# Five places for the raw first weights of the routed experts, in a graph layer with a mixture of experts

## What was changed

Raw chunks 0 to 2 of a routed expert keep their three places; chunks 3 and 4 land in the space of the node rows (`x_space`), which is free by then, and chunk 5 in the place of chunk 3. A turn of SyncE's loop orders chunks 0 to 4 of the next group first, then four chunks of this group's second weights, then chunk 5 and the last two chunks of second weights (for a group of several tiles in the other order). Chunk 5 waits until chunk 3 of the same expert has been split. The shared expert goes on with three places.

```diff
--- before.py
+++ after.py
@@ -1173,12 +1173,18 @@
     w1_lo = sb("w1_lo", [128, KD, FF], F32R, weights)
     w2 = sb("w2", [128, KF, D], F32, weights)
 
-    def first_part(c):
-        return nc.scalar.copy(w1_hi[:, c, :], w1_in_rows[:, c % RAW, :])
-
-    def second_part(c):
-        return nc.vector.tensor_tensor(w1_lo[:, c, :], w1_in_rows[:, c % RAW, :], w1_hi[:, c, :].bitcast(F32),
-                                       ALU.subtract)
+    def raw(c, shared=False):
+
+        if shared or c in EARLY:
+            return w1_in_rows[:, c % RAW, :]
+        at = (c - RAW) % 2 * FF
+        return x_space[:, at:at + FF]
+
+    def first_part(c, shared=False):
+        return nc.scalar.copy(w1_hi[:, c, :], raw(c, shared))
+
+    def second_part(c, shared=False):
+        return nc.vector.tensor_tensor(w1_lo[:, c, :], raw(c, shared), w1_hi[:, c, :].bitcast(F32), ALU.subtract)
 
 
     with stage(nc) as (ff, sem):
@@ -1267,15 +1273,23 @@
             def _(sp):
 
 
-                def load_w1(e, g):
-                    for c in range(KD):
-                        sp.wait_ge(w1_ok, g * KD + c + 1 - RAW)
+                def load_w1(e, g, chunks):
+
+                    for c in chunks:
+                        if c == KD - 1:
+                            sp.wait_ge(w1_ok, g * KD + RAW + 1)
+                        elif isinstance(g, int):
+                            sp.wait_ge(w1_ok, g * KD)
+                            if c in LATE:
+                                sp.wait_ge(xgT_lo_ok, 2 * SHARED)
+                        else:
+                            sp.wait_ge(w1_ok, g * KD - KD + (KD if c == RAW else c + 1))
                         sp.sem_inc(go_sp, 1)
-                        sp.dma_start(w1_in_rows[:, c % RAW, :], fc1_w[bass.ds(e, 1), c * 128:(c + 1) * 128, :]
+                        sp.dma_start(raw(c), fc1_w[bass.ds(e, 1), c * 128:(c + 1) * 128, :]
                                      .rearrange("o p n -> (o p) n")).then_inc(w1_in[c], 16)
 
-                def load_w2(e, before):
-                    for c in range(KD):
+                def load_w2(e, before, chunks=range(KD)):
+                    for c in chunks:
                         sp.wait_ge(w2_used, before * KD + c + 1)
                         sp.sem_inc(go_sp, 1)
                         sp.dma_start(w2[:, 2 * c:2 * c + 2, :], fc2_w[bass.ds(e, 1), c * 256:(c + 1) * 256, :]
@@ -1326,19 +1340,21 @@
                 sp.wait_ge(total_out, 32)
                 sp.wait_ge(token_out, 48)
                 groups = sp.value_load(last_group[0:1, 0:1], min_val=TOP, max_val=X)
-                load_w1(row_of(group_expert, 1, X - 1), 1)
+                load_w1(row_of(group_expert, 1, X - 1), 1, range(KD))
 
                 with sp.Fori(1, groups) as g:
                     e, before = row_of(group_expert, g, X - 1), row_of(group_before, g, MAXT - 1)
                     e_next, before_next = row_of(group_expert, g + 1, X - 1), row_of(group_before, g + 1, MAXT - 1)
 
 
+                    load_w1(e_next, g + 1, range(KD - 1))
+                    load_w2(e, before, range(KD - 2))
                     with sp.If(before_next - before == 1):
-                        load_w1(e_next, g + 1)
-                        load_w2(e, before)
+                        load_w1(e_next, g + 1, (KD - 1,))
+                        load_w2(e, before, (KD - 2, KD - 1))
                     with sp.Else():
-                        load_w2(e, before)
-                        load_w1(e_next, g + 1)
+                        load_w2(e, before, (KD - 2, KD - 1))
+                        load_w1(e_next, g + 1, (KD - 1,))
                 load_w2(row_of(group_expert, groups, X - 1), row_of(group_before, groups, MAXT - 1))
 
             @block.gpsimd
@@ -1619,7 +1635,7 @@
                         act.wait_ge(w1_in[c], 16)
                         if c >= RAW:
                             act.wait_ge(w1_ok, c + 1 - RAW)
-                        first_part(c).then_inc(w1_hi_ok, 1)
+                        first_part(c, True).then_inc(w1_hi_ok, 1)
 
                 def step(j, again):
                     if not isinstance(j, int):
@@ -1890,7 +1906,7 @@
                 def shared_parts(slices):
                     for c in slices:
                         dve.wait_ge(w1_hi_ok, c + 1)
-                        second_part(c).then_inc(w1_ok, 1)
+                        second_part(c, True).then_inc(w1_ok, 1)
 
                 rows_and_first()
                 shared_parts(EARLY)
```

## The computation

```python
scores = xf @ gate_w + gate_b                       # 625 tokens, 16 experts
scores = scores.at[:, :1].set(NEG_INF)              # expert 0 is shared
topv, topi = jax.lax.top_k(softmax(scores), 3)
h = einsum('td,edh->eth', xf, fc1_w) + fc1_b        # 768 -> 1536
h = layernorm(gelu(h)) * ln_w + ln_b
y = einsum('eth,ehd->etd', h, fc2_w) + fc2_b        # 1536 -> 768
out = einsum('te,etd->td', combine, y)
```

## Baseline

| | |
|---|---|
| time, median of 3 runs | 2151.44 us (2147.01 to 2153.61) |
| the profiled execution, its own time | 2147.21 us |
| its span in the trace | 2145.6 us |
| TensorE multiplies busy | 1791.8 us, 84% |
| VectorE, ScalarE, GpSimd busy | 63%, 39%, 40% |
| raw first weights, loads | 96 of 768 KB, median 6.1 us to landing |
| second weights, loads | 96 of 768 KB, median 5.3 us to landing |

### Its profile

The page is one execution under the profiler, slowest core; times in us unless marked ns, Lnnn a source line. Parts: engine busy times, 40 slices in busy tenths (PEclk is TensorE's granted clock), DMA queues, the critical chain, the costliest instruction groups (busy, mean ns, idle before and its releaser), DMA issues. The chain is left out here.

```text
span 2145.6 us, 35571 instructions
## 1 busy us (share of the span) xinstructions
PE 1791.8 (84%) x8050; PEld 1307.0 (61%) x8051; DVE 1356.1 (63%) x1791; ACT 833.0 (39%) x1837; POOL 856.1 (40%) x887
## 2 busy tenths in 40 slices
PE   0458979999937588999993669999999999999998
PEld 0335557777737555777772356766777666667665
DVE  7986768888859633555552576474625676556652
ACT  0551046777635402333331132244423344344431
POOL 3790025666612100665562236434343333334332
PEclk9999989999968799999996869999999999999999
DMA  9400013111153120221112070366732698747853
GB/s 299 127 1 4 1 55 70 42 42 42 37 141 94 42 84 25 46 40 40 40 40 67 1 259 10 87 227 200 227 127 73 206 311 296 236 150 242 290 194 101
DMA packets 105000, 247.49 MB, mean 115 GB/s; under 512 B 37472, under 2 KB 38230, under 8 KB 104197
## 3 DMA queue, kind: packets, MB, share of 16 engines
q1 hardware_dynamic: 64850, 200.10, 28.4%
q10 hardware_dynamic: 18720, 28.09, 5.2%
q0 software_dynamic: 21376, 18.62, 4.5%
HBM read 219.62 MB, written 30.43 MB: 117 GB/s over the span
## 5 line engine op out<-in xcount | busy, mean ns | idle before, releaser
L1506 PE MATMUL psum<-w,work 128*128 128x384 f32 x1344 | 446.3, 490 | 14.3 <-ACT work L1609 14.3
L770 POOL DMA_INDIRECT logit_tab<-logit,idx x352 | 339.3, 964 | 245.0 <-issue 118.2
L1506 PEld LDWEIGHTS psum<-w,work 128*128 128x128 f32 x1344 | 254.8, 192 | 185.1 <-issue 20.7
L805 PE MATMUL psum<-fs_hi,pick 125*128 x704 | 250.4, 356 | 56.8 <-ACT pick L851 28.4
L1180 DVE TENSOR_TENSOR w_lo<-w_in_rows,w_hi 128x1536 fp32r<-128x1536 f32 x96 | 198.5, 2096 | 105.6 <-ACT w_hi L1177 103.9
L805 PE MATMUL psum<-fd_hi,pick 125*128 x704 | 255.8, 363 | 0.0
L903 DVE SCALAR_TENSOR_TENSOR relu<-psum,attn_s 128x768 f32<-128x768 f32 x176 | 161.6, 955 | 139.5 <-PE psum L805 129.9
L805 PE MATMUL psum<-fd_lo,pick 125*128 x704 | 239.6, 340 | 0.0
L805 PE MATMUL psum<-fs_lo,pick 125*128 x704 | 239.6, 340 | 0.0
L1365 POOL PARTITION_BROADCAST all_rows<-row x112 | 200.8, 1793 | 91.6 <-DMA row<-in_L_ffn_ln_b 55.2
L1177 ACT CAST w_hi<-w_in_rows 128x1536 fp32r<-128x1536 f32 x96 | 138.6, 1481 | 173.7 <-DMA w_in_rows<-in_L_ffn_fc_w 165.8
(11 more groups left out here) (318 smaller groups left out, 2756.8 us busy)
## 6 DMA issues: line engine op xcount, KB each, us to landing
w_in_rows<-in_L_ffn_fc_w SPq DMA_DIRECT2D x96, 768.0 KB, 6.1
w<-in_L_ffn_fc_w SPq DMA_DIRECT2D x96, 768.0 KB, 5.3
rows<-row_tab ACTq DMA_DIRECT2D x92, 256.0 KB
logit_tab<-absent SPq DMA_DIRECT2D x5, 2187.5 KB
pair<-logit_tab SPq DMA_DIRECT2D x5, 2187.5 KB
logit_tab<-logit,idx POOLq DMA_INDIRECT x352
weights<-in_L_gnn_W1s SPq DMA_DIRECT2D x1, 2304.0 KB
weights<-in_L_gnn_W1d SPq DMA_DIRECT2D x1, 2304.0 KB
```

Of the source, the lines that this page charges most:

```text
L770: nc.gpsimd.indirect_dma_start(logit_tab[k], bass.IndirectOffsetOnAxis(ap=idx[:, u:u + 1], axis=0), logit[:, u, :], None).then_inc(scatter ...
L805: last = nc.tensor.matmul(psum[0:EB, to + lo:to + hi], pick[:, i, v, side * EB:(side + 1) * EB], parts[side][half][:, bass.ds(tiles[2 * (i ...
L1506: last = nc.tensor.matmul(bank[3 + b][:, 0:HALF], hT[:, c, :], w2[:, c, b * HALF:(b + 1) * HALF], start=(c == 0), stop=(c == KF - 1))
```

## A guess before measuring

The prediction took TensorE to set the pace in the routed tiles, about 29.9 us a tile. Its terms, -5.5 + 7 + 6 + 2 = about +9 us, gave 2160 us, range 2147 to 2174.

## On the chip

New time over old: 1.0031, so close to no change.

The changed kernel took 2157.92 us (median of 15 runs, 2154.37 to 2163.05) beside 2152.59 us of the kernel before (15 runs, 2145.11 to 2160.35): a ratio of 1.0031, 95% interval 1.0020 to 1.0042, or about 6.7 us slower. The spans of the two profiled executions lie further apart, 2155.8 and 2145.6 us, so by 10.2 us; 3.6 us of that arise before the routed tiles, where the code is the same.

A forecast was written before the change was run, and what follows sets the result against it.

The forecast's parts named there:

- Last tiles of experts with several tiles lose their stalls: In 4 of 8 stalls, raw loads came behind second weights; issued a tile sooner, these stalls go, about -5.5 us.
- One-tile experts behind one-tile experts get longer stalls: In the other 4 stalls nothing comes sooner; each grows about 1.7 us, together +7 us.
- one more 768 KB transfer ahead of the early chunks: In SyncE's queue, the sixth chunk's transfer, about 2.2 us between casts, makes each stall about 1.7 us longer.
- the split of chunk 3 to be done at about 1774 us: The sixth chunk waits for this split, then enters the queue just ahead of the last two second-weight loads.
- One-tile experts without a stall get one: Four one-tile experts, first or after several tiles: turn begins after their sixth chunk, about 1.5 us each, +6 us.
- Slower products behind long stalls: TensorE's multiplies behind a long stall run slower (12.27 us for 32), which may add 2 us.
- The strongest way to the other side: The queue has room, one-tile experts lose their stalls too, most of 14.3 us goes: 2140 us; chance of faster 0.13.
- the 14.3 us that the prediction held to be all that earlier weights can win: TensorE's waits for the copied hidden rows in routed tiles, 14.3 us in 8 places, as the most to win.

## Afterwards

### Why the prediction was right

The forecast was 2160 us, between 2147 and 2174, with the larger chance on slower; the kernel took 2157.92 us beside 2152.59. In what follows a stall is a wait of TensorE, ahead of its products with the second weights, for the hidden rows that ScalarE copies. The early chunks are chunks 0 to 2 of the next expert, which ScalarE casts ahead of that copy. Their lead is the time from their first issue to the moment when TensorE turns the hidden rows in that tile.

The main cause of the measured 0.31%, about 6.7 us, is that chunk 5 lands in the place of chunk 3, so that its load waits for a split that is made late, behind the hidden rows of a tile. SyncE issues in the order of its program: behind that one wait stand the last second weights and the whole next turn of its loop. In experts of one tile the lead of the next early chunks is 1.3 us shorter than before behind another expert of one tile (2.40 us and not 3.71, the mean of four tiles), and 3.7 us shorter behind an expert of several tiles. With chunk 5 in the place of chunk 2 instead, which is split early, with the waits that belong to it, and with everything else of the change kept, the kernel took 2134.98 us beside 2151.14 of the kernel before, a ratio of 0.9912.

Point by point, the prediction's terms and what was measured:

- Last tiles of experts with several tiles lose their stalls, -5.5 us. Right: four stalls of 5.4 us together are gone. With the order of before put back in these experts alone, four stalls of 3.8 us returned, the others grew by 2.6 us against the changed kernel, and the ratio to the kernel before rose from 1.0031 to 1.0066. So the sooner order wins most of it; what took away the other 1.6 us isn't shown.
- One-tile experts behind one-tile experts get longer stalls, +7 us. Right in direction, mis-sized, with the wrong reason: 8.9 us became 12.8, +3.9. The prediction laid it to one more 768 KB transfer ahead of the early chunks and put the wait of chunk 5 itself at nothing: it took the split of chunk 3 to be done at about 1774 us, a third of the way through the 6.40 us of three splits. That step failed. The first of the three took 3.06 us and ended at 1775.08, after the last second weights had been issued at 1774.95 (below). In the changed kernel all that stands behind chunk 5 has to follow this moment, and the lead falls by 1.31 us. Once issued, the early chunks do not land later but 0.34 us sooner than before (the third cast starts 9.11 us after the first issue, not 9.45), so 0.97 us reaches TensorE in each of the four tiles. With an eighth of the transfer the lead was no longer (2.13 us) and the stalls no shorter (17.5 us in these four); but there the early chunks also landed later, for a cause that stays open, so that a smaller price of the transfer isn't ruled out.
- One-tile experts without a stall get one, +6 us, since the loop's turn begins only after chunk 5. Right in kind and somewhat too large: 4.4 us in four places, and none of them with chunk 5 in the place of chunk 2.
- Slower products behind long stalls, +2 us. Too small: 4.2 us. They follow four stalls instead of two.

The split of chunk 3 in the kernel before, by its own line:

```profile
...
1772.02 3.06 DVE L1180 TENSOR_TENSOR w_lo<-w_in_rows,w_hi 128x1536 fp32r<-128x1536 f32 x1 [0.72 <-ACT w_hi L1177]
...
```

The terms add up to +9.5 us, the trace shows +7.1, the timed runs about +6.7. Two terms were priced too high, by 3.1 and 1.6 us, and one too low, by 2.2; that these errors partly offset each other, and the sum came out so near, is luck.

The strongest way to the other side, that the queue has room and one-tile experts lose their stalls too, was real: that is what the kernel with chunk 5 in the place of chunk 2 does (3.6 us of stalls are left of 14.3, and the products with the second weights fall from 446.3 to 442.5 us). The place of chunk 5, with the wait that belongs to it, kept the change from it. That kernel also gained more than the 14.3 us that the prediction held to be all that earlier weights can win: 16.2 us by the medians, since shorter stalls also leave fewer slow products.

### What to carry to other kernels

Where one engine issues all loads in the order of its program, a load whose place comes free late holds back all that stands behind it. Here the place of one load in six made the difference between 0.31% slower and 0.88% faster, so give late places to loads that nothing urgent follows. Judge such a change by when each later load is issued relative to the engine that needs it, not by how many are in flight. Take the end of a wait from the one instruction that ends it, not from the mean of a merged line. And price a wait of a few microseconds on TensorE with the slower products that may follow: here 4.2 us of slower products came with 2.9 us of longer waits.

### What the runs showed of the hardware

The granted clock falls behind some of the long stalls. Stretches of the changed kernel around the stall of 3.61 us (busy us and count by engine, then PEclk, DMA share, GB/s):

```profile
...
1761.50:1764.60 3.10, 0.00 (x0) 0.00 (x0) 3.01 (x2) 2.70 (x4) 2.38 (x1) 0.98 0.99 381
...
1764.60:1766.60 2.00, 1.92 (x3) 1.18 (x4) 2.00 (x2) 1.98 (x3) 0.52 (x1) 0.50 0.84 198
...
1766.60:1768.60 2.00, 2.00 (x5) 1.05 (x4) 2.00 (x4) 1.17 (x3) 0.91 (x1) 0.68 0.03 3
...
1768.60:1771.00 2.40, 2.40 (x9) 1.46 (x8) 2.24 (x5) 2.16 (x3) 1.63 (x3) 1.00 0.23 56
...
```

TensorE is idle, then gets 0.50, the lower of its two levels (1.2 of 2.4 GHz), for about 2 us or more, and 1.00 again: 32 products take 12.16 us, not 10.58. The Trainium skill's page "TensorE: Matmul & The Clock Gate" (Part 1: The HAM clock gate) says that the gate which follows the array's activity knows these two levels alone; the trace agrees where a stretch is short enough to hold one. The length of the stall alone doesn't decide it. In the kernel with the order of before in experts of several tiles, 32 products took 12.27 us behind a stall of 1.95 us and 10.58 behind one of 3.52:

```profile
...
1518.71 12.27 PE L1522 MATMUL psum<-w,work 128*128 128x384 f32 x32 [1.95 <-ACT work L1625]
...
2025.74 10.58 PE L1522 MATMUL psum<-w,work 128*128 128x384 f32 x32 [3.52 <-ACT work L1625]
...
```

The split of chunk 3, which holds SyncE's loop, takes longer than others, and in the changed kernel GpSimd spreads a row at the same time:

```profile
...
1779.77 1.79 POOL L1381 PARTITION_BROADCAST all_rows<-row  x1
...
1789.26 1.76 DVE L1187 TENSOR_TENSOR w_lo<-x_space,w_hi 128x1536 fp32r<-128x1536 f32 x1 [4.57 <-ACT w_hi L1184]
...
```

The split of chunk 3 from 1779.97 takes 3.07 us, the one at 1789.26, with no such neighbour, 1.76. It is so in all routed tiles of this trace: the 34 splits that start while GpSimd spreads a row take 1.99 to 3.22 us, the other 56 take 1.74 to 1.76. The Trainium skill's page "SBUF — State Buffer" (SBUF: two separate sides) says that a VectorE operation with two SBUF inputs and a GpSimd operation that reads SBUF lock each other out of a shared pair of ports. The durations agree with it in kind; no run here took the neighbour away.
